# A transformer block with routed experts: batch 1's scores from SBUF as float32 products, and turns of routed rows in float32r words

## The chip, the cores and the metric

The kernel runs on one core of a Trainium2 chip. What counts is the device time of one execution in microseconds (us). Engines: TensorE (PE; its weight loads are PEld), VectorE (DVE), ScalarE (ACT), GpSimd (POOL), and SyncE (SP), which here only issues DMAs.

## What is computed

Eight batches of 256 tokens with 256 features. Attention with 16 heads in 4 groups (one k and v of 16 features per group), a distance bias, output projection, residual and layer norm; then a gate picks 6 of 32 experts for each token, and the experts' and a shared network's outputs are added, with residual and layer norm.

```
q = (x @ Wq.T).reshape(B, S, G, rep, D)
k = (x @ Wk.T).reshape(B, S, G, D)
scores = jnp.einsum('bqgrd,bkgd->bgrqk', q, k) * scale + bias
attn = jax.nn.softmax(scores, axis=-1)
o = jnp.einsum('bgrqk,bkgd->bqgrd', attn, v).reshape(B, S, Hd)
x = _layernorm(x + o @ Wo.T)
...
g = jnp.einsum('td,eid->tei', xf, w11)
u = jnp.einsum('td,eid->tei', xf, w33)
act = jax.nn.silu(g) * u
y = jnp.einsum('tei,te,edi->td', act, c, w22)
shared = jax.nn.silu(xf @ sw1.T) * (xf @ sw3.T) @ sw2.T
x = _layernorm(x + y + shared)
```

## The kernel before

Every engine's program is written out in order, and semaphores tie them together.

**Attention** runs over the 8 batches (`attention_loop`, `body`). A batch has 4 groups `g` with 4 units `u` each; a unit is one score product (two heads, one block of 128 queries; 256 columns where `u` is even, 512 where it is odd). TensorE makes scores five units ahead (`scores`, L541), so batch b+1's first score stands in batch b's group 2. VectorE adds the bias and takes the maximum (`bias_max`, L1028), ScalarE the exponentials (L842), TensorE turns the probabilities (`turn_probs`, L555 and L558, three groups of four turns per `g`), ScalarE copies them, TensorE multiplies with v (`values`, L572, and its turns L578) and projects the output (L590). q, v and k of later batches are projected on the way (L505, L518, L524).

Scores come in two kinds. Batch 0's are float32 products from SBUF: ScalarE and VectorE write q to `q_first` and the two halves of k to `k_first` (parts of `x1T_all`), and GpSimd copies k into four cleared areas `k_spread`, one per group (L1462). From batch 1 on q and k are split into a high and a low part of float32r words (`split_q`, `split_k`), stored in scratch memory by SP (`store_qk`), and loaded again so that one float32r product has all pairs of parts in its 128 rows (`pack`, `q_pack`, `k_pack`). There is one scratch area and two pack buffers. A store waits until the previous batch's loads from scratch are through, a load until the stores have landed. SP's queue holds them between the loads of x, of weights and the copies of normed rows (`keep_x1`).

```
q_at, k_at = (q_first[:, pair], k_spread[g]) if b == 0 else (q_pack[par][:, 2 * g + pair], k_pack[par][:, g])
pe.matmul(SCORES[u][:, 0:2 * n], q_at[:, P * qb:P * qb + P], k_at[:, :, 0:n],
          start=True, stop=True).then_inc(scores_ready, 1)
```

**Routing**: VectorE makes the gate's choice two batches behind (`router_piece`), and GpSimd scatters each batch's rows to their experts' places in memory with twelve indirect DMAs (`dispatch`, L1454).

**Experts**: 128 slots of 128 rows. SP loads a slot's rows (`xg`), TensorE turns them in two transposes (`turn_rows`, L727: the rows are loaded as weights, the identity of 128 columns streams), ScalarE copies them, TensorE makes gate and up (`gate_up`, L737, four products of 128 columns) and down (`down`, L746, 256 columns), ScalarE and VectorE do the activation, and GpSimd scatters the result (L1469). `step(k)` on TensorE is: gate_up of slot k, turn_rows of slot k+2, down of slot k-1. A float32 product appears as two weight loads and two passes in the profile, a float32 turn or a float32r product as one.

**The end**: SP loads each token's six expert rows, TensorE sums ten tiles (L799), VectorE six (`final_add`, L1393), and ScalarE norms and stores.

Of the kernel before, what the change touches and what calls it, by code (L numbers as in the profile page):

```python
# [59 lines left out]
PACKS_BLANK = V_BLANK + 4  # L60
BIG = 3.0e38
# [54 lines left out]
def build(nc, xT, x, wq, wk, wv, wo, bias, consts, gate_w, expert_weights, sw1, sw3, sw2, out):  # L116
    ctx, early = ExitStack(), ExitStack()
    with ctx:
# [24 lines left out]
        tri = sb("tri", [P, P], BF16)  # L143
        ones_b = sb("ones_b", [P, P], BF16)
# [6 lines left out]
        xn = [sb(f"xn{i}", [P, 2, DIM]) for i in range(2)]  # L151
# [73 lines left out]
        q_first, k_first = x1T_all[:, :, 7 * SEQ:8 * SEQ], x1T_all[:, :, 2 * SEQ:3 * SEQ]  # L225
        k_spread = [x1T_all[:, :, (3 + g) * SEQ:(4 + g) * SEQ] for g in range(GROUPS)]
# [7 lines left out]
        xg_all = sb("xg_all", [P, UNROLL, ROW], F32, late)  # L234
        xg = [xg_all[:, k, :] for k in range(UNROLL)]
# [5 lines left out]
        w13_now = [t[:].rearrange("p t d -> p (t d)") for t in (xn[0], xn[1], resid)] + [w13_more[:]]  # L241
# [7 lines left out]
        xg_flat = xg_all[:].rearrange("p k n -> p (k n)")  # L249
        y_three = [xg_flat[:, 4 * DIM * i:4 * DIM * i + 3 * DIM] for i in range(2)]  # L250
# [67 lines left out]
        def packs(b):  # L318

            return 96 * ((b + 1) // 2)  # L320
# [48 lines left out]
        def _(sp):  # L369
# [5 lines left out]
            def load_xn(b, par):  # L375
                need(sp, ln_step, LN_STEPS * (b - 2) + 1)
                sp.dma_start(xn[par][:], x[bass.ds(b * SEQ, SEQ), :].rearrange("(t p) d -> p t d", p=P)
                             ).then_inc(xn_loaded[par], 16)

            def store_qk(b, par, h):  # L380


                if b > 1:
                    need_apart(sp, qk_packed[1 - par], packs(b - 1), passed)
                for c, (q_part, q_ready, k_part, k_ready) in enumerate((
                        (q_hi, q_hi_ready, k_hi, k_hi_ready), (q_lo, q_lo_ready, k_lo, k_lo_ready))):
                    sp.wait_ge(q_ready, b + 1 - c)
# [5 lines left out]
            def pack(b, par):  # L393


                need_apart(sp, qk_stored, 64 * b, passed)
                need(sp, scores_ready, 16 * (b - 1))
# [6 lines left out]
                if b < 3:  # L404
# [12 lines left out]
            store_qk(1, 1, 0)  # L417
            pack(1, 1)
# [9 lines left out]
            sp.wait_ge(pool_set_up, 5)  # L428
# [68 lines left out]
        def _(pe):  # L497
            def project_q(b, par, h):
                pe.wait_ge(xt_loaded[par], 16 * (h + 1))
                need(pe, q_hi_ready, b)  # L500
                need(pe, q_lo_ready, b - 1)
# [26 lines left out]
            def scores(b, par, h, g, u):  # L528
# [11 lines left out]
                q_at, k_at = (q_first[:, pair], k_spread[g]) if b == 0 else (q_pack[par][:, 2 * g + pair], k_pack[par][:, g])  # L540
# [40 lines left out]
            def project_out(b, par):  # L581
# [4 lines left out]
                pe.wait_ge(q_lo_ready, min(b + 3, BATCH - 1))  # L586
# [951 lines left out]
```

## Time and profile before

| what | value |
|---|---|
| median of 3 runs | 522.61 us (522.36 to 524.58) |
| the profiled execution | 523.23 us, its span 521.4 us |
| busy share PE, DVE, ACT, POOL | 88%, 70%, 61%, 45% |
| mean granted TensorE clock | 0.971 |
| chain that ended last | PE 51%, DVE 13%, DMA 11%, POOL 9%, issue 7%, ACT 6% |
| largest lines of that chain | L737 22%, L746 11%, L1454 9%, L727 5%, L1028 5% |
| on SP's queue, x28 and x14 | q_pack<-q_scratch 4.3 us to landing, k_pack<-k_scratch 6.3 us |

Times within the profile are us from the start of the span. The chain is followed back from the last instruction, at each step to what released it. Idle time stands in brackets with what ended it.

### The profile page before, as it was taken

What the parts mean: (1) busy time and instruction counts of PE and PEld (TensorE: products, weight loads), DVE (VectorE), ACT (ScalarE), POOL (GpSimd) and SP (SyncE); (2) the same over time, 40 slices, a digit from 0 to 9 for tenths busy, and PEclk for the clock granted to TensorE, in tenths of its full rate; (3) what the DMA queues carried; (4) which work ended last, traced back from release to release, by engine and by line L of the source; (5) the groups of instructions that cost most, each with busy time, mean ns of one, the idle gap of its engine ahead of it and who ended that gap; (6) DMA issues with size and microseconds to landing.
All of it is one profiled execution on the core that took longest, in us unless ns stands there. A gap on an engine that the chain in (4) does not pass through costs nothing.

```text
span 521.4 us, 13073 instructions
## 1 busy us (share of the span) xinstructions
PE 460.5 (88%) x3234; PEld 381.8 (73%) x3235; DVE 367.5 (70%) x1710; ACT 319.3 (61%) x1087; POOL 232.1 (45%) x249
## 2 busy tenths in 40 slices
PE   5968887979797888798889999999999999999983
PEld 3646666757575666544379999999999999998762
DVE  4534769797979898877267777777777777770764
ACT  2877988989888989551025655555555555552034
POOL 4000000536362637477716576666666666573000
PEclk9998998989989988999899999999999999999998
DMA  6386684859596629999759855555555555423994
GB/s 202 122 197 207 134 204 110 225 133 259 168 247 167 188 70 296 290 402 415 289 159 284 251 146 166 153 163 161 154 156 161 164 159 172 123 53 153 420 412 143
DMA packets 62692, 105.30 MB, mean 202 GB/s; under 512 B 9133, under 2 KB 45746, under 8 KB 61496
## 3 DMA queue, kind: packets, MB, share of 16 engines
q1 hardware_dynamic: 47448, 72.00, 47.0%
q0 software_dynamic: 10752, 26.13, 15.3%
q10 hardware_dynamic: 4448, 6.65, 4.2%
q8 instruction: 19, 0.31, 0.3%
q14 instruction: 25, 0.20, 0.1%
HBM read 62.20 MB, written 42.54 MB: 201 GB/s over the span
## 4 chain that ended last, share of the span: by engine, by line
PE 51%; DVE 13%; DMA 11%; POOL 9%; issue 7%; ACT 6%; SPq 1%; POOLq 0%; DVEq 0%; ACTq 0%
PE bank L737 22%; PE bank L746 11%; POOL routed L1454 9%; DVE s_neg L1028 5%; PE bank L727 5%; DMA expert_w<-expert_out 5%; ACT probs L842 4%; PE bank L505 3%; PE bank L572 2%; PE bank L541 2%; DMA k_pack<-k_scratch 2%; PE bank L524 1%; ACT pT L853 1%; DMA k_scratch<-k_lo 1%; PE bank L555 1%
## 5 line engine op out<-in xcount | busy, mean ns | idle before, releaser
L1469 POOL DMA_INDIRECT expert_out<-rows,out_row x128 | 131.5, 1028 | 81.2 <-issue 61.5
L1454 POOL DMA_INDIRECT routed<-rows,position x96 | 93.7, 976 | 155.0 <-DVE position L1192 126.6
L842 ACT ACTIVATE probs<-s_neg,m_neg 128x128 f32<-128x128 f32 (+1 forms) x256 | 114.0, 450 | 17.8 <-DVE m_neg L1028 16.3
L1028 DVE CUSTOM_DVE_ANT_0 s_neg<-bank,bias_sb 128x128 f32<-128x128 f32 (+1 forms) x256 | 79.6, 351 | 27.7 <-PE bank L541 26.3
L945 ACT ACTIVATE eg<-bank 128x128 f32<-128x128 f32 x128 | 35.5, 277 | 83.1 <-PE bank L737 81.7
L746 PE MATMUL bank<-expert_w,ea 128*128 x256 | 78.6, 389 | 2.4 <-issue 1.2
L541 PE MATMUL bank<-k_pack,q_pack 128*128 128x256 f32 x112 | 51.7, 462 | 24.3 <-DVE m_neg L1028 19.6
L737 PEld LDWEIGHTS bank<-x1T,xn 128*128 128x128 f32 x512 | 67.1, 192 | 3.6 <-issue 0.4
L737 PE MATMUL bank<-x1T,xn 128*128 128x128 f32 x512 | 67.6, 275 | 0.2 <-ACT x1T L935 0.2
L952 ACT ACTIVATE rows<-bank,pick 128x256 f32<-128x256 f32 x128 | 60.0, 468 | 2.7 <-DVE out_row L1362 2.4
L853 ACT ACTIVATE pT<-bank 128x512 f32<-128x512 f32 x96 | 55.8, 583 | 3.2 <-PE bank L555 3.2
L935 ACT ACTIVATE x1T<-bank 128x256 f32<-128x256 f32 x128 | 49.1, 384 | 6.6 <-PE bank L727 6.3
L727 PE MATMUL bank<-cst,xg_all 128*128 128x128 f32 x256 | 48.9, 273 | 1.2 <-DMA xg_all<-routed 1.2
L842 ACT ACTIVATION_READ_ACCUMULATOR probs<-s_neg,m_neg 128x1 f32 x256 | 49.7, 194 | 0.0
L1334 DVE COPY xn<-expert_w 128x512 f32 x64 | 30.1, 471 | 23.5 <-issue 22.0
L555 PE MATMUL bank<-cst,probs 128*128 128x128 f32 x256 | 41.0, 287 | 6.2 <-ACT probs L842 6.2
L541 PEld LDWEIGHTS bank<-k_pack,q_pack 128*128 128x128 f32 x112 | 22.6, 202 | 32.2 <-DVE m_neg L1028 26.5
L1345 DVE SCALAR_TENSOR_TENSOR pick_of<-xg_all,slot_e 128x12 f32<-128x12 f32 x128 | 29.2, 228 | 24.0 <-ACT eg L945 23.5
L746 PEld LDWEIGHTS bank<-expert_w,ea 128*128 128x128 f32 x256 | 38.6, 191 | 6.0 <-issue 5.4
L555 PEld LDWEIGHTS bank<-cst,probs 128*128 128x128 f32 x256 | 31.5, 146 | 13.0 <-ACT probs L842 8.6
L1349 DVE TENSOR_TENSOR ea<-bank,eg 128x128 f32<-128x128 f32 x128 | 36.2, 283 | 0.0
L737 PEld LDWEIGHTS bank<-x1T,w_more 128*128 128x128 f32 x256 | 33.6, 192 | 1.6
(169 smaller groups left out, 800.9 us busy)
## 6 DMA issues: line engine op xcount, KB each, us to landing
xg_all<-routed SPq DMA_DIRECT2D x128, 137.5 KB, 2.2
expert_w<-expert_out SPq DMA_DIRECT2D x16, 768.0 KB, 13.1
expert_w<-expert_weights SPq DMA_DIRECT2D x9, 1024.0 KB, 20.5
q_pack<-q_scratch SPq DMA_DIRECT2D x28, 256.0 KB, 4.3
routed<-empty SPq DMA_DIRECT2D x8, 550.0 KB
k_pack<-k_scratch SPq DMA_DIRECT2D x14, 256.0 KB, 6.3
expert_w<-expert_weights ACTq DMA_DIRECT2D x8, 384.0 KB, 4.3
xt<-xT SPq DMA_DIRECT2D x8, 256.0 KB
```

The costliest lines, as they stand in the source:

```text
L541: pe.matmul(SCORES[u][:, 0:2 * n], q_at[:, P * qb:P * qb + P], k_at[:, :, 0:n], start=True, stop=True).then_inc(scores_ready, 1)
L555: last = pe.transpose(pb[:, at:at + P], probs[g % 2][qb][:, r, 0:P], ident)
L727: last = pe.transpose((KV_BANK, Q_BANK)[at % 2][:, P * c:P * c + P], xg[at][:, P * c:P * c + P], ident)
L737: last = pe.matmul(S_BANK[k % 2][:, INTER * half:INTER * half + P], w13_now[k % 4][:, 2 * INTER * c + INTER * half:2 * INTER * c + INTER * ...
L746: pe.matmul(SLOT_DOWN[at % 4][:, 0:DIM], ea[at % 2][:], w2_sb[:, bass.ds(e, 1), :].rearrange("p a n -> p (a n)"), start=True, stop=True).t ...
L842: act.activation(probs[g % 2][qb][:, 2 * pair + r, :], s_neg[u][:, r, 0:n], ACT.Exp, bias=m_neg[:, u, r:r + 1], scale=-1.0, accum_out=row_ ...
L853: act.activation(dst.rearrange("p r t -> p (r t)"), T_BANK[(3 * g + j) % 2][:], ACT.Copy).then_inc(pt_copied, 1)
L935: act.activation(xgT[at % 4].rearrange("p c t -> p (c t)"), (KV_BANK, Q_BANK)[at % 2][:, 0:DIM], ACT.Copy).then_inc(xg_copied[at], 1)
L952: act.activation(ey[at], SLOT_DOWN[at % 4][:, 0:DIM], ACT.Copy, scale=pick[:, at, 0:1]).then_inc(ey_ready[at], 1)
L1028: dve.tensor_tensor_reduce(out=s_neg[u][:, r, 0:n], in0=SCORES[u][:, n * r:n * r + n], in1=bias_sb[:, REP * g + 2 * pair + r, SEQ - n:SEQ] ...
L1454: pool.indirect_dma_start(routed, bass.IndirectOffsetOnAxis(ap=position[b % ROW_BUFS][:, t, j:j + 1], axis=0), rows[b % ROW_BUFS][:, t, :] ...
L1469: pool.indirect_dma_start(expert_out, bass.IndirectOffsetOnAxis(ap=out_row[:, k:k + 1], axis=0), ey[k], None, bounds_check=TOKENS * TOPK - ...
```

## The change

Batch 1 is treated like batch 0: `q_first`, `k_first` and `k_spread` become pairs, the second of them in `x_sum`, which is cleared by GpSimd with one more memset and filled by `keep_q(1)` and `keep_k_even(1)` on ScalarE, `keep_k_odd(1)` on VectorE, and four more copies on GpSimd. Batch 1's stores and loads through scratch are gone, and counts of semaphores are set back by one batch. The load of batches 2 and 3 waits for no scores, since both pack buffers are fresh. The slots' rows `xg_all` are declared as float32r words, the identity is cast once into `ident_r`, and the turns write float32r words. `xn0` and `xn1` become one tile, and the final sums' buffers `y_three` move from `xg_all` to `x1T_all` and `xn_both`.

```diff
-        xn = [sb(f"xn{i}", [P, 2, DIM]) for i in range(2)]
+        xn_both = sb("xn_both", [P, 2, 2, DIM])
+        xn = [xn_both[:, i] for i in range(2)]
+        ident_r = sb("ident_r", [P, P], F32R)
...
-        q_first, k_first = x1T_all[:, :, 7 * SEQ:8 * SEQ], x1T_all[:, :, 2 * SEQ:3 * SEQ]
-        k_spread = [x1T_all[:, :, (3 + g) * SEQ:(4 + g) * SEQ] for g in range(GROUPS)]
+        q_first = [x1T_all[:, :, 7 * SEQ:8 * SEQ], x_sum[:, 14:16]]
+        k_first = [x1T_all[:, :, 2 * SEQ:3 * SEQ], x_sum[:, 4:6]]
+        k_spread = [[x1T_all[:, :, (3 + g) * SEQ:(4 + g) * SEQ] for g in range(GROUPS)],
+                    [x_sum[:, 6 + 2 * g:8 + 2 * g] for g in range(GROUPS)]]
...
-        xg_all = sb("xg_all", [P, UNROLL, ROW], F32, late)
-        xg = [xg_all[:, k, :] for k in range(UNROLL)]
+        xg_all = sb("xg_all", [P, UNROLL, ROW], F32R, late)
+        xg_r = [xg_all[:, k, :] for k in range(UNROLL)]
+        xg = [t.bitcast(F32) for t in xg_r]
...
-        y_three = [xg_flat[:, 4 * DIM * i:4 * DIM * i + 3 * DIM] for i in range(2)]
+        y_three = [f_flat[:, 3072:3072 + 3 * DIM], xn_both[:].rearrange("p i t d -> p (i t d)")[:, 0:3 * DIM]]
...
-            return 96 * ((b + 1) // 2)
+            return 96 * (b // 2)
...
-                if b > 1:
+                if b > 2:
                     need_apart(sp, qk_packed[1 - par], packs(b - 1), passed)
...
-                need_apart(sp, qk_stored, 64 * b, passed)
-                need(sp, scores_ready, 16 * (b - 1))
+                need_apart(sp, qk_stored, 64 * (b - 1), passed)
+                if b > 3:
+                    sp.wait_ge(scores_ready, 16 * (b - 1))
...
             load_xt(2, 0)
-            store_qk(1, 1, 0)
-            pack(1, 1)
...
-                if b == 0 and u == 0:
-                    pe.wait_ge(q_hi_ready, 1)
-                    pe.wait_ge(pool_set_up, 5 + ROW_BUFS + g + 1)
+                if b < 2 and u == 0:
+                    pe.wait_ge(q_hi_ready, b + 1)
+                    pe.wait_ge(pool_set_up, 6 + ROW_BUFS + GROUPS * b + g + 1)
...
-                    last = pe.transpose((KV_BANK, Q_BANK)[at % 2][:, P * c:P * c + P],
-                                        xg[at][:, P * c:P * c + P], ident)
+                    last = pe.transpose((KV_BANK, Q_BANK)[at % 2][:, P * c:P * c + P].bitcast(F32R),
+                                        xg_r[at][:, P * c:P * c + P], ident_r[:])
...
+            pe.wait_ge(set_up, SET_UP)
             for k in range(2):
                 turn_rows(k, Turn(pe, 0), 0)
...
             for u in range(4):
                 exps(0, 0, 0, u)
-            split_q(1)
+            keep_q(1)
             copy_v(0, 0)
-            split_k(1)
+            keep_k_even(1)
...
+            dve.tensor_copy(ident_r[:], ident).then_inc(set_up, 1)
...
-            split_q(1)
-            split_k(1)
+            keep_k_odd(1)
...
+            pool.memset(x_sum[:, 6:14], 0.0).then_inc(pool_set_up, 1)
...
-            pool.wait_ge(pool_set_up, 5 + ROW_BUFS)
-            pool.wait_ge(k_lo_ready, 1)
-            for g in range(GROUPS):
-                at = slice(2 * HD * g, 2 * HD * g + 2 * HD)
-                pool.tensor_copy(k_spread[g][at], k_first[at]).then_inc(pool_set_up, 1)
+            pool.wait_ge(pool_set_up, 6 + ROW_BUFS)
+            for b in range(2):
+                pool.wait_ge(k_lo_ready, b + 1)
+                for g in range(GROUPS):
+                    at = slice(2 * HD * g, 2 * HD * g + 2 * HD)
+                    pool.tensor_copy(k_spread[b][g][at], k_first[b][at]).then_inc(pool_set_up, 1)
```

How instructions stand, before and after, at three places. SP's queue from batch 2's load of x (`xt`) on, before (`q_hi`, `k_hi`, `q_lo`, `k_lo` are the parts to be stored):

```order
L372 DMA xt<-xT 128x2x256
L388 DMA q_scratch<-q_hi 8x16x512
L391 DMA k_scratch<-k_hi 4x32x256
L388 DMA q_scratch<-q_lo 8x16x512
L391 DMA k_scratch<-k_lo 4x32x256
L402 DMA q_pack<-q_scratch 32x4x512 x4
L407 DMA k_pack<-k_scratch 64x4x256 x2
L377 DMA xn<-x 128x2x256 x2
L421 DMA wo_sb<-wo 128x512
```

and after:

```order
L377 DMA xt<-xT 128x2x256
L382 DMA xn_both<-x 128x2x256 x2
L425 DMA wo_sb<-wo 128x512
L426 DMA gw_sb<-gate_w 128x64
L427 DMA sw_sb<-sw 128x512
L428 DMA sw_sb<-sw 128x512
L429 DMA sw_sb<-sw 128x512
L433 DMA routed<-empty 128x275
L377 DMA xt<-xT 128x2x256
L393 DMA q_scratch<-q_hi 8x16x512
```

Batch 1's six issues of rows are gone from between the loads, ten DMAs in all, and the loads of x, the weights and the empty rows stand directly behind `xt`, ahead of batch 2's first store (the last row).

TensorE behind batch 0's first values, where batch 1's scores alternate with the turns of batch 0's probabilities, before:

```order
L541 MATMUL bank<-k_pack,q_pack 128x512
L555 MATMUL bank<-cst,probs 128x128 x4
L541 MATMUL bank<-k_pack,q_pack 128x256
L555 MATMUL bank<-cst,probs 128x128 x4
L541 MATMUL bank<-k_pack,q_pack 128x512
L558 MATMUL bank<-cst,probs 128x128 x4
```

and after:

```order
L545 MATMUL bank<-x_sum 128x512
L559 MATMUL bank<-cst,probs 128x128 x4
L545 MATMUL bank<-x_sum 128x256
L559 MATMUL bank<-cst,probs 128x128 x4
L545 MATMUL bank<-x_sum 128x512
L562 MATMUL bank<-cst,probs 128x128 x4
```

The order is the same; the scores read `x_sum` in place of the packs, and are float32 products.

TensorE in the slots' loop: gate_up, the two turns, the expert's address, down; before:

```order
L737 MATMUL bank<-x1T,xn 128x128 x4
L727 MATMUL bank<-cst,xg_all 128x128 x2
L746 REGISTER_ALU x2
L746 ISA
L746 MATMUL bank<-expert_w,ea 128x256
```

and after:

```order
L741 MATMUL bank<-x1T,xn_both 128x128 x4
L731 MATMUL bank<-ident_r,xg_all 128x128 x2
L750 REGISTER_ALU x2
L750 ISA
L750 MATMUL bank<-expert_w,ea 128x256
```

Nothing moves; the turns read the float32r identity.

## Rows read from the trace of the kernel before

**Rows 1.** First line of the page

```profile
span 521.4 us, 13073 instructions
```

**Rows 2.** Busy time by stretch, the start of the attention stage

```profile
core 0: us, PE busy (x) PEld busy (x) DVE busy (x) ACT busy (x) POOL busy (x), PEclk, DMA share, GB/s
17.98:33.72 15.74, 15.63 (x81) 11.01 (x79) 8.79 (x50) 14.38 (x54) 0.00 (x0) 1.00 0.53 134
33.72:38.43 4.71, 0.16 (x2) 0.00 (x0) 0.65 (x4) 2.32 (x10) 0.00 (x0) 0.82 1.12 252
38.43:61.90 23.47, 20.67 (x161) 15.87 (x161) 13.16 (x69) 17.92 (x68) 0.00 (x0) 0.89 0.70 183
```

**Rows 3.** Chain in order of time: start us, us, what

```profile
20.62 7.31 DMA k_scratch<-k_lo
...
30.48 7.91 DMA k_pack<-k_scratch
...
48.67 1.73 PE bank L505 x8
50.40 0.23 PE bank L541
...
51.07 0.84 PE bank L518 x8
51.91 0.92 PE bank L524 x4
52.83 0.12 PE bank L541
52.94 1.44 PE bank L572 x32
```

**Rows 4.** Timeline of TensorE: start us, us, engine, line, tiles, count, idle before

```profile
38.43 0.58 PE L541 MATMUL bank<-k_pack,q_pack 128*128 128x256 f32 x1 [4.55 <-DMA k_pack<-k_scratch]
...
57.63 1.89 PE L590 MATMUL bank<-wo_sb,attn_T 128*128 128x256 f32 x8
```

**Rows 5.** Timeline of TensorE, one slot in the middle of the loop

```profile
381.10 1.05 PE L737 MATMUL bank<-x1T,xn 128*128 128x128 f32 x8
381.99 0.38 PE L727 MATMUL bank<-cst,xg_all 128*128 128x128 f32 x2
382.21 0.60 PE L746 MATMUL bank<-expert_w,ea 128*128 x2
382.64 1.05 PE L737 MATMUL bank<-x1T,xn 128*128 128x128 f32 x8
```

**Rows 6.** Timeline of TensorE, two of the last slots, which turn nothing

```profile
466.99 1.05 PE L737 MATMUL bank<-x1T,resid 128*128 128x128 f32 x8
...
468.32 0.94 PE L737 MATMUL bank<-x1T,w_more 128*128 128x128 f32 x7
```

**Rows 7.** Costliest groups of the page: GpSimd's scatters

```profile
L1454 POOL DMA_INDIRECT routed<-rows,position x96 | 93.7, 976 | 155.0 <-DVE position L1192 126.6
```

**Rows 8.** Timeline of TensorE, scores and turns of batch 0

```profile
19.71 0.60 PE L541 MATMUL bank<-x1T_all 128*128 128x256 f32 x2
20.14 0.60 PE L555 MATMUL bank<-cst,probs 128*128 128x128 f32 x4
20.58 1.02 PE L541 MATMUL bank<-x1T_all 128*128 128x512 f32 x2
21.44 0.60 PE L558 MATMUL bank<-cst,probs 128*128 128x128 f32 x4
```

**Rows 9.** Timeline of VectorE: the low half of batch 2's k

```profile
31.02 0.42 DVE L1015 TENSOR_TENSOR k_lo<-bank,k_hi 128x256 fp32r<-128x256 f32 x1
```

**Rows 10.** Timeline of TensorE's weight loads: two float32 turns after a wait

```profile
266.58 0.14 PEld L727 LDWEIGHTS bank<-cst,xg_all 128*128 128x128 f32 x1
...
266.63 0.14 PEld L727 LDWEIGHTS bank<-cst,xg_all 128*128 128x128 f32 x1
```

**Rows 11.** Timeline of TensorE's weight loads: a float32r score after a wait

```profile
56.73 0.19 PEld L541 LDWEIGHTS bank<-k_pack,q_pack 128*128 128x128 f32 x1 [1.00 <-DVE m_neg L1028]
56.87 0.58 PEld L558 LDWEIGHTS bank<-cst,probs 128*128 128x128 f32 x4
```

More of the change, by code:

```diff
@@ L60 @@
 PACKS_BLANK = V_BLANK + 4
+SET_UP = PACKS_BLANK + 5
 BIG = 3.0e38
@@ L240, in build @@
         w13_more = sb("w13_more", [P, 2 * INTER * KC], F32, late)
-        w13_now = [t[:].rearrange("p t d -> p (t d)") for t in (xn[0], xn[1], resid)] + [w13_more[:]]
+        w13_now = [t.rearrange("p t d -> p (t d)") for t in (xn[0], xn[1], resid[:])] + [w13_more[:]]
         ea = [sb(f"ea{i}", [P, INTER], F32, late) for i in range(2)]
@@ L539, in scores @@
                 n = (qb + 1) * P
-                q_at, k_at = (q_first[:, pair], k_spread[g]) if b == 0 else (q_pack[par][:, 2 * g + pair], k_pack[par][:, g])
+                q_at, k_at = (q_first[b][:, pair], k_spread[b][g]) if b < 2 else (q_pack[par][:, 2 * g + pair], k_pack[par][:, g])
                 pe.matmul(SCORES[u][:, 0:2 * n], q_at[:, P * qb:P * qb + P], k_at[:, :, 0:n],
@@ L896, in body, with keep_q, keep_k_even @@
                             copy_x1t(b - 1, o, h - 1 + par)
-            act.wait_ge(kv_projected, 1)
-            act.wait_ge(cst_loaded, 16)
-            act.activation(k_first[:, 0, :], KV_BANK[:, 0:SEQ], ACT.Copy, scale=cst[:, C_HALF:C_HALF + 1]
-                           ).then_inc(k_hi_ready, 1)
-            act.wait_ge(q_projected, 1)
-            act.activation(q_first, Q_BANK[:].rearrange("p (m t) -> p m t", m=2), ACT.Copy, scale=QSCALE
-                           ).then_inc(q_hi_ready, 1)
+            def keep_q(b):
+                act.wait_ge(q_projected, b + 1)
+                act.activation(q_first[b], Q_BANK[:].rearrange("p (m t) -> p m t", m=2), ACT.Copy, scale=QSCALE
+                               ).then_inc(q_hi_ready, 1)
+            def keep_k_even(b):
+                act.wait_ge(kv_projected, b + 1)
+                act.activation(k_first[b][:, 0, :], KV_BANK[:, 0:SEQ], ACT.Copy, scale=cst[:, C_HALF:C_HALF + 1]
+                               ).then_inc(k_hi_ready, 1)
+            act.wait_ge(cst_loaded, 16)
+            keep_k_even(0)
+            keep_q(0)
             for u in range(4):
                 exps(0, 0, 0, u)
-            split_q(1)
+            keep_q(1)
             copy_v(0, 0)
-            split_k(1)
+            keep_k_even(1)
             attention_loop(act, body)
@@ L1066, in ln_stats @@
                 dve.tensor_tensor(resid[:].rearrange("p t d -> p (t d)"), Q_BANK[:],
-                                  xn[par][:].rearrange("p t d -> p (t d)"), ALU.add).then_inc(ln_step, 1)
+                                  xn[par].rearrange("p t d -> p (t d)"), ALU.add).then_inc(ln_step, 1)
                 dve.wait_ge(ln_step, n + 1)
@@ L1231, in body, with keep_k_odd @@
                             invert(b, par, 1)
-            dve.wait_ge(k_hi_ready, 1)
-            dve.tensor_scalar(k_first[:, 1, :], KV_BANK[:, 0:SEQ], cst[:, C_HALF + 1:C_HALF + 2], None,
-                              ALU.mult).then_inc(k_lo_ready, 1)
+            def keep_k_odd(b):
+                dve.wait_ge(k_hi_ready, b + 1)
+                dve.tensor_scalar(k_first[b][:, 1, :], KV_BANK[:, 0:SEQ], cst[:, C_HALF + 1:C_HALF + 2], None,
+                                  ALU.mult).then_inc(k_lo_ready, 1)
+            keep_k_odd(0)
             for u in range(4):
                 bias_max(0, 0, u)
-            split_q(1)
-            split_k(1)
+            keep_k_odd(1)
             attention_loop(dve, body)
```

23 lines of the change are left out of this document (11 added, 12 removed).

## The prediction

> **What bounds the kernel now.** I read the page's chain of waits first, then that chain in order of time, then the busy time of stretches, then single rows of TensorE. The span is 521.4 us [rows 1] of an execution that took 523.23 us; the median of the runs is 522.61, so 0.62 below it. All sums are differences, taken from 522.61 at the end. Two places matter.
>
> The start. TensorE is busy 15.63 of 15.74 us while batch 0's scores run as float32 products from SBUF, and then 0.16 of 4.71 us: it has nothing to do until batch 1's operands are back from memory [rows 2]. The chain passes through that trip: 7.31 us until the last half of k has landed in its scratch, 7.91 us until k_pack is filled [rows 3], and batch 1's first score starts at 38.43 after 4.55 us of idle [rows 4]. The granted clock is 0.82 in the gap's stretch and 0.89 in the next one [rows 2]: after the idle time TensorE drops to its 1.2 GHz level and runs its first work there.
>
> The slots. 128 slots follow each other in a fixed pattern on TensorE: gate and up products 0.89 us, the two turns of routed rows 0.22, the down product 0.43, in all 1.54 [rows 5]. TensorE has no idle time in these rows. The last slots have no turns left to make, and there gate_up follows gate_up after 1.33 [rows 6]. So down to 1.33 us no other engine and no transfer holds the pattern up, and what a turn gains or loses goes into the time in full.
>
> Between the two places the shift made at the start has to survive. GpSimd's scatters wait for VectorE's positions in all but a few of their waits (126.6 of 155.0 us) [rows 7], positions come from attention, and the slots start when the last scatter is in. So an attention that is earlier by so much starts the slots earlier by as much.
>
> **The change part by part, first the start.** Batch 1's first score needs, after the change, q_first[1], k_first[1] and GpSimd's four spread copies of k, all made from projections that stand ahead of the scores that begin at 17.98 [rows 2]; they are ready over ten microseconds ahead of 33.7, so the wait is gone. In its place stands TensorE's own work. A float32 score costs 0.43 us with 256 columns and 0.86 with 512: the starts 19.71 to 20.14 and 20.58 to 21.44 [rows 8]. The four turns of probabilities between them take 0.44. The same scores in float32r words take 0.12 and 0.23 [rows 3]. Batch 1 has 8 of each, so TensorE gets 8 x 0.31 + 8 x 0.63 = 7.5 us more work.
>
> The stretch to sum is the one from batch 1's first score to batch 2's first, now 38.43 to 61.90. At full clock it holds: scores 8 x 0.43 + 8 x 0.86 = 10.3; twelve groups of four turns at 0.44 = 5.3; q of batch 3 1.73, v 0.84 and k 0.92 [rows 3]; values twice, 2 x 1.44 [rows 3] and their turns, 2 x 0.2; the output projection, 1.7 (eight passes like those of q) [rows 3, 4]. Together 24.1 us. It can begin at 33.7, where the gap now begins [rows 2], and so would end at 57.8 without any stall. Batch 0 shows that this mix runs nearly without stalls (15.63 of 15.74). I add 0.2 for the places where batch 1 has what batch 0 lacks (norm and layer norm on VectorE), which gives 58.0 in place of 61.90: **minus 3.9 us**; with ScalarE following a little closer behind TensorE afterwards I take minus 4.0.
>
> Who is late next: ScalarE is busy 17.92 us in that stretch, VectorE 13.16 [rows 2]. It ends batch 0's work near 36 (2.32 us of it after 33.72), so with 17.92 more it would be through by 54, ahead of TensorE's 58; TensorE is the bound in batch 1, and from batch 2 on all is as before. Bounds: no better than minus 5.2 (the sum, and another microsecond if ScalarE's lag vanishes), no worse than minus 1.4, if the 2.8 us of idle that the stretch has now (23.47 less 20.67) came back on top of the sum.
>
> Batch 2's trip is now the first. SP loses ten issues of batch 1 (four stores, six loads) and comes to batch 2's stores as soon as its halves are there; the last is made by VectorE at 31.02 to 31.44 [rows 9]. With 7.31 and 7.91 us for the legs and some 2 us of issues between them it lands near 49, needed at 58.0. Nine microseconds of cover; without it each microsecond late is one lost. Batch 3 needs the scratch that batch 2's loads free at 49; its own trip then lands near 66, and its first score is above 75. The loads of x, wo and the shared weights stand ahead of these stores in SP's queue, as the change moves them forward; they wait for nothing that is late, so they only share the transfer engines with the bias.
>
> Edits at nothing: VectorE's cast of the identity is one short instruction before a wait for the first projection; GpSimd's clearing of x_sum is of the size of that of x1T_all and is over before the first copy; its four copies for batch 1 run while it waits for positions anyway; keep_q and keep_k replace four split instructions by three on ScalarE and VectorE. The final sums' new buffers carry the same instructions. If TensorE's wait for the identity mattered it would be once, before the first slot, 250 us after it is met.
>
> **The turns.** 126 of the 128 pairs stand in the pattern. Per pair there are three intervals of 0.11: last gate_up product to first turn, first to second, second to down. What an interval is set by can be read where TensorE starts from rest. Of two float32 turns the second's weight load starts 0.05 to 0.06 after the first's [rows 10], so a turn's load is that short, and its interval of 0.11 is its product. Of a float32r score, the next load starts 0.14 after its own [rows 11]: that is its load. Its product is fast: 256 columns more cost 0.11 [rows 3], so 128 columns take 0.05.
>
> The trace has no float32r turn. Its product should be the 0.05. Its load lies between 0.05 (a float32 turn's) and 0.14 (a float32r score's). I take 0.08: nearest to the turn's, plus the 0.02 to 0.03 by which a float32r load exceeds the 0.11 of a float32 product. Then first to second turn shrinks from 0.11 to 0.08. The third interval keeps 0.11, since the down product's float32 weights must be loaded behind the second turn, and that takes as long as in any gate_up pair. The first keeps 0.11, plus up to 0.02 for the change of kind that the scores show (0.12 for 0.11 of columns); I take 0.01. Net minus 0.018 per slot, **minus 2.3 us** in 126. Bounds: load 0.05 and no extra, minus 0.05, minus 6.3 us; load 0.13 in the first two intervals, plus 0.04, plus 5.0 us.
>
> The Trainium skill speaks against this part ("TensorE: Matmul & The Clock Gate", on LDWEIGHTS): a load of 128 columns takes 128/1.2 = 107 ns whatever it holds. By that rule a turn stays load-bound at 0.11 and the term is zero. The trace does not agree for a float32 turn [rows 10].
>
> Sum: 522.6 - 4.0 - 2.3 = **516.3 us**.
>
> **The rivals.**
> 1. Turns don't change: the interval stays at 0.11 because the load, not the product, sets it, or because a float32r turn streams its identity as slowly as a float32 one. For it: that interval equals a gate_up load. Against: [rows 10]. 522.6 - 4.0 = 518.6. Chance 0.18.
> 2. Turns at the best bound: 522.6 - 4.0 - 6.3 = 512.3. Chance 0.11.
> 3. Batch 1 is bound by VectorE and ScalarE after all, because a float32 score lengthens each hand-over to VectorE by 0.6 us in a three-bank rotation; the stalls come back: 522.6 - 1.4 - 2.3 = 518.9. Batch 0 speaks against it. Chance 0.09.
> 4. Float32r loads of 0.13: 522.6 - 4.0 + 5.0 = 523.6. Chance 0.06.
> 5. Batch 2's trip is over nine microseconds late (bias and weights in its way), and a gap of the old kind opens one batch later: at a gap of 4, 520.3 or above. Chance 0.03.
> 6. The other side: a float32r turn does not have its load pulled ahead, and each turn costs load plus product, 0.13 + 0.05 = 0.18 in place of 0.11. That is 0.14 per slot, 17.6 us, and 536.2 in all. It decides as soon as a slot takes 0.052 more than 1.54 (then 6.6 us eat the start's 4.0 and 2.6 more). Against it: behind a float32 turn a float32r score costs hardly more than its columns [rows 3]. Chance 0.03.
>
> The forecast has the remaining 0.50. **Numbers.** A measurement of this kernel tells 0.5%, 2.6 us, from no change. Faster means below 520.0: the forecast, rivals 1 and 2, most of 3, together 0.86, less 0.02 for the unforeseen: 0.84. Same takes 4, 5 and the rest of 3: 0.11. Slower 0.05. The range reaches from the best turns, 511.5, over rivals 1 and 3 and their spread to 521.0.
>
> **What would show it.** Right: no idle of TensorE near 34 us, its clock full there, batch 2's first score near 58, and slots that start 4 us earlier; batch 2's k_pack landed near 49. Slot pattern near 1.52 with 0.20 for the turns, of which the saving lies between first and second. Wrong: a wait for k_pack ahead of batch 2; TensorE idle in batch 1 while VectorE finishes a maximum; a slot of 1.54 or more.

## The result, and the profile after

The changed kernel takes 520.57 us (median of 10 runs, 518.32 to 523.72), the kernel before in the same rounds 523.7. The ratio is 0.9936, interval 0.9908 to 0.9964: **3.3 us less** (1.9 to 4.8), where 6.3 were forecast. The profiled execution took 520.44 us, with a span of 518.6.

**The start** first. Busy time by stretch, changed kernel, the stretches of [rows 2]:

```profile
core 0: us, PE busy (x) PEld busy (x) DVE busy (x) ACT busy (x) POOL busy (x), PEclk, DMA share, GB/s
17.98:33.72 15.74, 15.54 (x79) 11.03 (x78) 8.62 (x49) 13.85 (x52) 2.62 (x5) 1.00 0.49 153
33.72:38.43 4.71, 4.71 (x51) 3.10 (x50) 2.89 (x14) 4.07 (x17) 0.00 (x0) 1.00 0.43 120
38.43:61.90 23.47, 23.36 (x173) 16.65 (x171) 14.18 (x78) 20.35 (x77) 0.00 (x0) 1.00 0.60 141
```

The gap is gone: TensorE is busy 4.71 of 4.71 us where it was busy 0.16, at full clock in both stretches. Its timeline at batch 1's first score and at batch 2's:

```profile
34.27 0.60 PE L545 MATMUL bank<-x_sum 128*128 128x256 f32 x2
34.80 1.51 PE L576 MATMUL bank<-pT,v_sb 128*32 128x256 f32 x32
...
58.71 0.60 PE L562 MATMUL bank<-cst,probs 128*128 128x128 f32 x4
59.07 0.36 PE L545 MATMUL bank<-k_pack,q_pack 128*128 128x256 f32 x1
```

Batch 2's first score stands at 59.07 with no wait ahead of it, against 61.90 [rows 2]. The last issue for its k_pack begins at 43.1, and the next batches' loads of it land 6.6 to 7.7 us after their issue, so this one lands near 50 (an estimate).

**The slots.** TensorE in the changed kernel, two ordinary slots and then one behind a read of the expert word:

```profile
378.76 1.05 PE L741 MATMUL bank<-x1T,xn_both 128*128 128x128 f32 x8
379.57 0.37 PE L731 MATMUL bank<-ident_r,xg_all 128*128 128x128 f32 x2
379.78 0.66 PE L750 MATMUL bank<-expert_w,ea 128*128 x2
380.28 1.05 PE L741 MATMUL bank<-x1T,xn_both 128*128 128x128 f32 x8
381.09 0.37 PE L731 MATMUL bank<-ident_r,xg_all 128*128 128x128 f32 x2
381.30 0.67 PE L750 MATMUL bank<-expert_w,ea 128*128 x2
381.80 1.05 PE L741 MATMUL bank<-x1T,resid 128*128 128x128 f32 x8
382.61 0.36 PE L731 MATMUL bank<-ident_r,xg_all 128*128 128x128 f32 x2
383.26 0.69 PE L750 MATMUL bank<-expert_w,ea 128*128 x2 [0.29 <-DVE ea L1363]
383.79 1.05 PE L741 MATMUL bank<-x1T,w_more 128*128 128x128 f32 x8
```

The ordinary slot is 1.52 us from gate_up to gate_up, against 1.54 [rows 5]. The third is 1.99: 0.65 us lie between the start of its turns and that of its down product, where 0.21 do in the others. VectorE at the same place:

```profile
380.53 0.28 DVE L1363 TENSOR_TENSOR ea<-bank,eg 128x128 f32<-128x128 f32 x1
380.85 0.17 DVE L1366 TENSOR_REDUCE pick<-pick_of 128x2 f32<-128x12 f32 x1
380.97 0.22 DVE L1376 SCALAR_TENSOR_TENSOR out_row<-pick,again,xg_all 128x1 int32<-128x1 f32 x1
381.92 0.67 DVE L1348 COPY xn_both<-expert_w 128x512 f32 x1 [0.73 <-issue]
382.51 0.21 DVE L1359 SCALAR_TENSOR_TENSOR pick_of<-xg_all,slot_e 128x12 f32<-128x12 f32 x1
382.64 0.28 DVE L1363 TENSOR_TENSOR ea<-bank,eg 128x128 f32<-128x128 f32 x1
```

Here VectorE reads the next expert word (`word_of`): one number that holds the expert names of four slots, which it needs to know whose weights to copy. It shows as 0.73 us of "issue" ahead of the copy. It is register work, which the profile doesn't count as busy; the trace has it as a load (0.31), register operations and their check, at line 1343. The copy then takes 0.67 us instead of 0.43. So ea, which the down product needs, comes 2.11 us after the last one, over a slot's 1.52, and the down product is late. The kernel before did the same with the same durations. TensorE there, and VectorE there:

```profile
384.19 1.05 PE L737 MATMUL bank<-x1T,resid 128*128 128x128 f32 x8
385.08 0.38 PE L727 MATMUL bank<-cst,xg_all 128*128 128x128 f32 x2
385.60 0.69 PE L746 MATMUL bank<-expert_w,ea 128*128 x2
386.13 1.05 PE L737 MATMUL bank<-x1T,w_more 128*128 128x128 f32 x8
```

```profile
384.25 0.67 DVE L1334 COPY xn<-expert_w 128x512 f32 x1 [0.73 <-issue]
384.84 0.21 DVE L1345 SCALAR_TENSOR_TENSOR pick_of<-xg_all,slot_e 128x12 f32<-128x12 f32 x1
384.98 0.28 DVE L1349 TENSOR_TENSOR ea<-bank,eg 128x128 f32<-128x128 f32 x1
```

That slot took 1.94, with 0.52 from its turns to its down product. What the turns saved around it was waited for there instead.

Each eight slots of the loop have two such reads. In the kernel before the two slots take 1.94 to 1.98 and 1.57 to 1.72 us from gate_up to gate_up, in the changed one 1.99 to 2.05 and 1.62 to 1.78. In the 80 slots that are measured next, the longer of the two is each time the one whose copy took longer than its 0.43, but for the loop's first, which has 0.98 of issue instead. In the long ones ea comes 2.06 to 2.14 us after the last one, in the others 1.83 to 1.85. So the read alone makes a slot a little too long, and the read with the long copy makes it much too long. The first 24 slots stand ahead of the loop. From the seventh on, their reads show 0.51 to 0.57 of issue and no copy behind them is long:

```profile
286.51 0.43 DVE L1348 COPY xn_both<-expert_w 128x512 f32 x1 [0.52 <-issue]
```

ea comes there after 1.61 to 1.67 us, and the slots take their 1.52 and 1.54: ahead of the loop the read costs no time. Over 80 slots of the loop, from the down product of slot 24 to that of slot 104, TensorE's timeline has in the kernel before

```profile
306.71 0.38 PE L746 MATMUL bank<-expert_w,ea 128*128 x1
...
435.00 0.38 PE L746 MATMUL bank<-expert_w,ea 128*128 x1
```

and in the changed kernel

```profile
304.50 0.45 PE L750 MATMUL bank<-expert_w,ea 128*128 x1
...
432.31 0.45 PE L750 MATMUL bank<-expert_w,ea 128*128 x1
```

128.29 against 127.81: a fifth of them would be 25.66 and 25.56 us for sixteen slots. A saving of 0.10 stands where 16 x 0.026 = 0.41 should (0.026 is measured below, without the word). This measure, **us per sixteen slots**, is used for all kernels below, always between the same two down products.

**Between attention and slots** the two profiles differ by something that the change didn't do. From the last scatter to the first sent row it is 11.44 us before (261.15 to 272.59) and 13.66 after (256.46 to 270.12). The granted clock there is, in the changed kernel and then in the one before:

```profile
256.40:270.10 13.70, 8.58 (x54) 7.80 (x52) 5.56 (x20) 2.90 (x9) 0.97 (x1) 0.75 0.51 138
```

```profile
261.10:272.60 11.50, 10.11 (x65) 8.40 (x65) 7.37 (x25) 2.86 (x9) 0.98 (x2) 1.00 0.55 151
```

It goes with no single edit. In the 14 profiled executions the clock there is full in two, the kernel before and the same without word reads (11.4 us both), 0.87 in two (12.7) and 0.74 to 0.77 in ten (13.3 to 14.8), among them the kernel before with its word moved (13.9) and that with only the turns changed (14.0). In the two at full clock TensorE idled 1.1 to 1.2 us ahead of the first turns, in the others 2.7 to 5.0. All eight kernels with the changed start are among those below full clock; whether the earlier start has a part in that is open. It explains most of why the profiles are only 2.8 us apart though the last scatter is 4.7 earlier. Single waits of TensorE for routed rows also come early in the slots, at a different place in each kernel (here [0.73 <-DMA xg_all<-routed] at 282.94, in a slot of 2.63).

### The profile page after: what moved, and what is told of

Read it like the earlier page. It is cut to its first block, busy times and chain, and to the rows that moved or that the text cites. A ratio compares the mean times of both kernels' runs of the same rounds, so it can differ in the third digit from the quotient of the medians.

```text
span 518.6 us, 13097 instructions
## 1 busy us (share of the span) xinstructions
PE 460.6 (89%) x3250; PEld 381.1 (73%) x3251; DVE 366.9 (71%) x1710; ACT 319.5 (62%) x1087; POOL 236.3 (46%) x254
## 4 chain that ended last, share of the span: by engine, by line
PE 55%; DVE 14%; DMA 8%; issue 7%; POOL 7%; ACT 6%; SPq 1%; DVEq 0%; POOLq 0%; ACTq 0%
PE bank L741 21%; PE bank L750 12%; POOL routed L1469 7%; DVE s_neg L1040 6%; DMA expert_w<-expert_out 5%; PE bank L545 4%; ACT probs L847 4%; PE bank L731 3%; PE bank L509 3%; PE bank L559 3%; PE bank L576 2%; DMA xg_all<-routed 2%; PE bank L528 2%; ACT pT L858 1%; PE bank L522 1%
## 5 line engine op out<-in xcount | busy, mean ns | idle before, releaser
L847 ACT ACTIVATE probs<-s_neg,m_neg 128x128 f32<-128x128 f32 (+1 forms) x256 | 114.0, 450 | 13.9 <-DVE m_neg L1040 12.7
L750 PE MATMUL bank<-expert_w,ea 128*128 x256 | 85.8, 417 | 4.2 <-DVE ea L1363 3.1
L741 PEld LDWEIGHTS bank<-x1T,xn_both 128*128 128x128 f32 x512 | 68.3, 195 | 3.7 <-issue 0.5
L741 PE MATMUL bank<-x1T,xn_both 128*128 128x128 f32 x512 | 69.2, 279 | 0.1
L545 PE MATMUL bank<-k_pack,q_pack 128*128 128x256 f32 x96 | 44.3, 461 | 19.8 <-DVE m_neg L1040 19.8
L731 PE MATMUL bank<-ident_r,xg_all 128*128 128x128 f32 x256 | 47.4, 268 | 5.7 <-DMA xg_all<-routed 5.7
L1348 DVE COPY xn_both<-expert_w 128x512 f32 x64 | 30.0, 471 | 24.5 <-issue 23.3
L545 PEld LDWEIGHTS bank<-k_pack,q_pack 128*128 128x128 f32 x96 | 19.2, 200 | 26.8 <-DVE m_neg L1040 26.1
L731 PEld LDWEIGHTS bank<-ident_r,xg_all 128*128 128x128 f32 x256 | 32.7, 144 | 6.4 <-issue 5.4
```

The source lines that it names most:

```text
L731: last = pe.transpose((KV_BANK, Q_BANK)[at % 2][:, P * c:P * c + P].bitcast(F32R), xg_r[at][:, P * c:P * c + P], ident_r[:])
L741: last = pe.matmul(S_BANK[k % 2][:, INTER * half:INTER * half + P], w13_now[k % 4][:, 2 * INTER * c + INTER * half:2 * INTER * c + INTER * ...
L750: pe.matmul(SLOT_DOWN[at % 4][:, 0:DIM], ea[at % 2][:], w2_sb[:, bass.ds(e, 1), :].rearrange("p a n -> p (a n)"), start=True, stop=True).t ...
L847: act.activation(probs[g % 2][qb][:, 2 * pair + r, :], s_neg[u][:, r, 0:n], ACT.Exp, bias=m_neg[:, u, r:r + 1], scale=-1.0, accum_out=row_ ...
```

## The experiments

In the diffs, names are those of the kernel. The ratios are to the kernel before, run on the same chip in the same rounds (its medians there were 524.4 to 524.7 us, and 523.7 for the changed kernel's), so times of different rows compare best by their ratios: 0.001 is 0.5 us.

| kernel | median us | ratio (interval) | sixteen slots |
|---|---|---|---|
| before | 522.61 (3 runs) | 1 | 25.66 |
| changed | 520.57 | 0.9936 (0.9908 to 0.9964) | 25.56 |
| turns only | 523.71 | 0.9978 (0.9947 to 1.0009) | 25.55 |
| batch 1 only | 521.26 | 0.9932 (0.9903 to 0.9960) | 25.66 |
| word first, changed | 518.26 | 0.9880 (0.9842 to 0.9917) | 25.21 |
| word first, before | 523.35 | 0.9985 (0.9954 to 1.0016) | 25.52 |
| one turn, before | 519.26 | 0.9909 (0.9877 to 0.9940) | 25.13 |
| no word, changed | 513.81 | 0.9803 (0.9768 to 0.9837) | 24.28 |
| no word, before | 518.00 | 0.9899 (0.9861 to 0.9937) | 24.69 |
| word mid, changed | 522.04 | 0.9958 (0.9928 to 0.9987) | 25.95 |
| scores doubled | 522.41 | 0.9962 (0.9939 to 0.9986) | 25.55 |
| word third, changed | 518.62 | 0.9883 (0.9845 to 0.9921) | 25.17 |
| word third, before | 522.02 | 0.9951 (0.9925 to 0.9977) | 25.25 |
| word twice, changed | 538.01 | 1.0266 (1.0232 to 1.0301) | 27.79 |

### The two parts apart

Turns only, on the kernel before (with ident_r, and the buffers of y_three moved as in the change):

```
-                                        xg[at][:, P * c:P * c + P], ident)
+                                        xg_r[at][:, P * c:P * c + P], ident_r[:])
```

> The kernel before with only its slots' turns in float32r words (and the buffers that this needs). The prediction's theory (a turn's saving counts in full, minus 0.018 to 0.028 in each of 126 slots): minus 2.3 to minus 3.5 us against before. Theory of VectorE's word (every fourth slot VectorE reads the expert word, and the down product behind it waits for VectorE, so that what the turns save around it is given back): minus 0.3 to minus 1 us, the ordinary slot at 1.52 but the turn of eight at 12.76 to 12.80. If the long slot of 2.59 us that waits for routed rows in the changed kernel comes from the turns, it is here too.

Measured: minus 1.2 us (from minus 2.8 to plus 0.5), sixteen slots 25.55. The ordinary slot is 1.52 here as well, and eight slots take 12.78. The slots are as the theory of VectorE's word says; the time alone, whose interval reaches from before's time to the prediction's 2.3 less, doesn't choose. Single early waits come here too, so they need no early start.

Batch 1 only, the changed kernel with that edit taken back:

> The changed kernel with its slots' turns in float32 words again, so only batch 1's scores differ from before. All theories: first slot near 263.3 and minus 3.9 us from it, if the slots that follow take the same time as before (201.9 from the first gate_up to the last). If the slot of 2.59 us comes from the earlier start and not from the turns, it is here too and the gain is about 3 us; then this kernel is as fast as the changed one or slower by less than 1 us.

Measured: minus 3.6 us (2.1 to 5.1), sixteen slots 25.66 as before. The gain of the whole change, 3.3, is the start's within the uncertainty. But the first slot began at 265.95 and not near 263.3: attention after batch 2's first score takes a microsecond or two more or less from execution to execution (its last scatter starts at 259.33, the changed kernel's at 256.46).

### Is TensorE the bound in batch 1?

On the changed kernel:

```
+                if b == 1 and qb == 0:
+                    pe.matmul(SCORES[u][:, 0:2 * n], q_at[:, P * qb:P * qb + P], k_at[:, :, 0:n],
+                              start=True, stop=True)
```

> The changed kernel in which each of batch 1's eight scores with 256 columns is computed twice (the second overwrites the first). The start's theory (after the change TensorE is the bound in batch 1, and what it gains or loses there moves the slots): 8 x 0.43 = 3.4 us later at batch 2's first score, at the last scatter and at the end, plus 3.4 us against the changed kernel. The rival that ScalarE and VectorE bound batch 1: plus 0 to 1 us.

TensorE's timeline there:

```profile
33.57 0.60 PE L546 MATMUL bank<-x_sum 128*128 128x256 f32 x2
34.00 0.59 PE L548 MATMUL bank<-x_sum 128*128 128x256 f32 x2
...
61.00 0.60 PE L565 MATMUL bank<-cst,probs 128*128 128x128 f32 x4
61.36 0.36 PE L548 MATMUL bank<-k_pack,q_pack 128*128 128x256 f32 x1
```

Each doubled score costs its 0.43 more. From batch 1's first score to batch 2's it is 27.79 us, 3.0 more than the changed kernel's 24.80, of 3.4 expected; the six other kernels with the changed start have 24.80 there too. So TensorE bounds batch 1. The whole time doesn't settle it: by the ratios it is plus 1.4 us (they are uncertain by 1.2 and 1.5), short of the expected 3.4, and the last scatter came 2.0 later, which is less than the 3.7 by which it differs among the kernels without doubled scores (255.64 to 259.33).

### VectorE's word

First its place. On the changed kernel and on the one before:

```
+                if turn.exists(k, 4) and k % PACKED == 0:
+                    held["word"] = word_of(turn.turn * (UNROLL // PACKED) + k // PACKED + 1)
                 if turn.exists(k, 0):
                     turn.wait(dve, e_silu, k, 0)
...
                 if turn.exists(k, 4):
-                    if k % PACKED == 0:
-                        held["word"] = word_of(turn.turn * (UNROLL // PACKED) + k // PACKED + 1)
```

> The changed kernel with VectorE's read of the next expert word moved to the beginning of its slot, ahead of the wait for the silu, so that it no longer stands between a slot's row names and the next slot's product. Theory of VectorE's word: the two long slots in each turn of eight shrink, by 0.1 to 0.5 us each, so minus 1.5 to minus 10 us against the changed kernel. Theory that TensorE's own word or the loop's branch makes them long: no change within 0.5 us.

> The kernel before with the same move of VectorE's word. Theory of VectorE's word: a gain too, but a smaller one than on the changed kernel (its turns are longer, so less is left to shrink), and the difference between the two kernels with the word first grows from 3.2 us toward 3.9 + 2.3 to 3.5 = 6 to 7 us. The other theories: no change, and the difference stays 3.2.

Measured: minus 6.3 us and minus 0.8 against before, so 5.5 between the two (the intervals, some 2 us each way, are wide), where 3.3 are between the kernels without the move. Sixteen slots: 25.21 and 25.52. The same edit is worth 0.35 per sixteen slots with float32r turns and 0.14 with float32 ones. This agrees with a second holder, of which TensorE hides more when its turns are long; but the pair with the word in the third slot, below, doesn't repeat the difference. With the word first the changed kernel is 2.9 us faster than without the move, by the ratios; nothing here was faster and still computed everything.

Then its absence. VectorE copies a fixed expert (the gate and up products are those of the wrong experts), so the read of the word goes, and with it the register operations that take each slot's expert out of it. TensorE still reads its own words, for the down products:

```
-                e = dve.snap((word >> (5 * (s % PACKED))) & (EXPERTS - 1), min_val=0, max_val=EXPERTS - 1)
+                e = s
```

> The changed kernel where VectorE copies the weights of a fixed expert in each slot instead of the one in the word (the gate and up products are then of the wrong experts), so VectorE has no word to read and nothing to work out of it. Theory of VectorE's word: sixteen slots take 24.4 to 24.7 us instead of 25.5, minus 5 to minus 7 us against the changed kernel. If TensorE's own word or the branch is the cause: minus 1 us or less.

> The same edit on the kernel before (same part left out of the computation). Theory of VectorE's word: minus 4 to minus 6 us against before, and the two kernels without a word lie 3.9 + 3.5 = 7 us apart, since float32r turns then save their 0.028 us in nearly every slot. Theory of a fixed bound per turn of eight that has nothing to do with VectorE: they stay 3 to 4 us apart.

Every slot of the loop now takes what only the ordinary ones took. The 80 slots, without the word, in the changed kernel and in the one before:

```profile
304.72 0.45 PE L750 MATMUL bank<-expert_w,ea 128*128 x1
...
426.12 0.45 PE L750 MATMUL bank<-expert_w,ea 128*128 x1
```

```profile
306.11 0.38 PE L746 MATMUL bank<-expert_w,ea 128*128 x1
...
429.57 0.38 PE L746 MATMUL bank<-expert_w,ea 128*128 x1
```

121.40 and 123.46 us: 1.518 and 1.543 per slot, and 24.28 and 24.69 per sixteen. So TensorE's own word and the loop's branch, which both kernels keep, aren't what made the slots long. The turns' saving stands whole, 0.026 in each, 0.41 per sixteen. From the first sent row to the last it is 192.50 and 195.85, so 3.3 us for all slots, where 3.5 were expected and the kernels with the word differ by 0.3 (the first 24 slots hold some 0.9 us more of waits for routed rows in the changed kernel's profile than in that of the one before; without them it would be 1.2). The whole kernels are 10.3 and 5.3 us below the kernel before, 4.2 apart by their medians and 5.0 by their ratios, not 7, so of the start's 3.9 only one to two show in this pair. In their profiles the last scatter is 2.6 us earlier (257.83 for 260.42), and 2.1 of that is lost again ahead of the first sent row, where the granted clock is 0.75 in the one and 1.00 in the other (13.5 and 11.4 us). What TensorE waits for ahead of the down product, as a group of the page, in the changed kernel, without the word, and with each word read twice:

```profile
L750 PE MATMUL bank<-expert_w,ea 128*128 x256 | 85.8, 417 | 4.2 <-DVE ea L1363 3.1
```

```profile
L750 PE MATMUL bank<-expert_w,ea 128*128 x256 | 85.1, 414 | 0.6 <-DVE ea L1363 0.6
```

```profile
L750 PE MATMUL bank<-expert_w,ea 128*128 x256 | 86.5, 420 | 20.6 <-DVE ea L1363 20.0
```

The last is of this kernel, the changed one with a second, unused read:

```
                     if k % PACKED == 0:
+                        word_of(turn.turn * (UNROLL // PACKED) + k // PACKED + 1)
                         held["word"] = word_of(turn.turn * (UNROLL // PACKED) + k // PACKED + 1)
```

> The changed kernel in which VectorE reads each word twice, at its old place (the second result is used). Theory of VectorE: a read costs about 0.7 us of its time, the slot behind it is already late, so nearly all of it is paid: 0.6 to 0.7 us in 26 slots, plus 15 to 19 us. If VectorE's word is covered by TensorE's work: no change.

Measured: 1.0266 against the changed kernel's 0.9936, plus 17.3 us. VectorE's timeline in it:

```profile
323.05 0.43 DVE L1348 COPY xn_both<-expert_w 128x512 f32 x1 [1.35 <-issue]
329.97 0.43 DVE L1348 COPY xn_both<-expert_w 128x512 f32 x1 [1.42 <-issue]
```

1.35 to 1.42 us in place of 0.70 to 0.73: a read costs 0.6 to 0.7. Sixteen slots grow by 2.23, which is 0.56 for each of the four reads. Nearly all of what is added is paid, in the size expected. This run adds nothing but reads, so reads alone are enough to lengthen slots; the second one does so ahead of the loop as well.

### One turn less

```
-                for c in range(KC):
+                for c in range(1):
                     last = pe.transpose((KV_BANK, Q_BANK)[at % 2][:, P * c:P * c + P],
```

> The kernel before with only the first of a slot's two turns (the second half of each routed row is not turned, so its part of the gate and up products is computed on old words). The prediction's theory that a slot is held by TensorE alone: 0.11 less in each of 126 slots, minus 13.7 us. Theory of VectorE: the ordinary slots shorten to about what VectorE takes for one (its rows end 1.3 us apart), but the slots behind a word or a loop's end grow by what the others save; the turn of eight shrinks from 12.8 only to VectorE's own sum, near 12.2, so minus 4 to minus 9 us.

Measured: minus 4.8 us (3.1 to 6.4) where the prediction's theory wants 13.7. Most slots take 1.43 to 1.45 (0.10 less), but the two in each eight that have a word read take 2.05 to 2.17 and 1.78 to 1.80, so that sixteen slots save 0.53 of 1.76 (eight take 12.6, where 12.2 was expected). Here a saving four times the change's is taken back by two thirds at the same places. The prediction's premise, that nothing but TensorE holds the slots, is refuted for the kernel before.

### Other places for the word: two misses

On the changed kernel, read in the second and sixth slot and held in a register until needed:

```
+                    if k % PACKED == 0:
+                        held["word"] = held["next"]
+                    if k % PACKED == 1 and turn.exists(k, 7):
+                        held["next"] = word_of(turn.turn * (UNROLL // PACKED) + (k + 3) // PACKED + 1)
```

> The changed kernel in which VectorE reads the next word in the second and sixth slot of each turn of eight, where no branch or new turn's counts stand, and holds it until the first and fifth. Theory of VectorE (word, branch and counts add up in one slot and exceed the slack that the down product leaves): the slot of 2.0 us shrinks to 1.6 and the others grow by 0.1 at most, so minus 3 to minus 6 us against the changed kernel, and 0 to 3 us below the one with the word first. Theory that the word's place is of no account: no change against the changed kernel.

Measured: 25.95 per sixteen, more than the changed kernel's 25.56, and 1.2 us more in the whole by the ratios (within their uncertainty), where a gain of 3 to 6 was expected. Many of the word slots look like this, TensorE first and VectorE second:

```profile
330.18 0.36 PE L731 MATMUL bank<-ident_r,xg_all 128*128 128x128 f32 x2
330.84 0.69 PE L750 MATMUL bank<-expert_w,ea 128*128 x2 [0.30 <-DVE ea L1363]
```

```profile
329.45 0.71 DVE L1348 COPY xn_both<-expert_w 128x512 f32 x1 [0.80 <-issue]
330.08 0.21 DVE L1359 SCALAR_TENSOR_TENSOR pick_of<-xg_all,slot_e 128x12 f32<-128x12 f32 x1
```

So the branch is not needed to make a long slot: a read and a long copy do without it.

At the beginning of the third and seventh slot, ahead of the wait for the silu, on the changed kernel and on the one before:

```
+                if k % PACKED == 2 and turn.exists(k, 6):
+                    held["next"] = word_of(turn.turn * (UNROLL // PACKED) + (k + 2) // PACKED + 1)
                 if turn.exists(k, 0):
```

> The changed kernel in which VectorE reads the next word at the beginning of the third and seventh slot of each turn of eight, ahead of the wait for the silu, and holds it until the fifth and first. Theory of VectorE, as the runs so far sharpen it (a word read costs little in its idle time before the silu, and much behind the row's name or together with the branch): sixteen slots in 24.5 to 24.9 us, minus 4 to minus 7 us against the changed kernel and minus 1 to minus 4 against the one with the word first. If only the amount of VectorE's work counts and not its place, as the kernel with the word in the middle left possible: within 1 us of the one with the word first.

> The same move of the word on the kernel before, with float32 turns and batch 1's trip. Theory of VectorE: sixteen slots in 24.8 to 25.2 us, 0.3 to 0.4 above the changed kernel with the same move, so that the turns' saving is there again (2.5 to 3.3 us in the slots), and 6 to 7 us between the two in all.

Measured: minus 6.1 and minus 2.6 us against before, 3.6 between them, not 6 to 7. Sixteen slots are 25.17 and 25.25: no gain over the word first on the changed kernel, which is what was expected if only the amount of VectorE's work counted; and the turns' saving is mostly gone again (0.08 of 0.41). That a read early in a slot is cheaper than one behind the row's name holds for both kernels in both early places (25.17 to 25.52 against 25.56 to 25.95). So the place counts too. Why one early place suits one kernel and not the other isn't settled.

## Why the prediction was half right

- **The start: right in mechanism, right in size within the uncertainty.** Minus 4.0 was forecast. With batch 1 alone it is minus 3.6 (2.1 to 5.1). As forecast, there is no wait at 34, the clock is full, TensorE has no idle time, VectorE and ScalarE are through in time, and k_pack is in near 50, for a forecast of 49. The length of the stretch was not quite: in this profile batch 2's first score is 2.8 earlier, not 3.9. The stretch itself took 24.8 instead of the 24.1 summed (0.4 of it where two scores follow each other directly, at 39.98, and take 1.66 for the 1.29 of the sum; the rest in tenths ahead of the value products), and it began at 34.27 instead of 33.7, since all of this execution runs 0.4 us behind: its first q projection took 3.45 us. Rivals 3 and 5 didn't come.
- **The turn's own price: right in sign, under by a third.** Forecast 1.52 and minus 0.018 per slot; measured 1.518 and minus 0.026 (no word, both kernels). Its parts were wrong: the saving came out of other intervals than the one that it was put in. By the two timelines of TensorE (in the changed kernel's trace 374.85, 374.88, 375.02, 375.08 for the last gate_up product, the two turns and the down product; before 381.88, 381.99, 382.10, 382.21), the three intervals went from 0.11, 0.11, 0.11 to 0.03, 0.14, 0.06. The second, in which the saving was to be, grew; the first and third shrank; and the down product's two halves stand 0.07 further apart. The prediction had taken the 0.05 to 0.06 between two loads from rest [rows 10] for a float32 turn's load, and so the 0.11 of the interval for its product; in the slots the loads of the two float32 turns begin 0.11 apart, and those of the two float32r turns too. The Trainium skill's rule for a load of 128 columns, 107 ns ("TensorE: Matmul & The Clock Gate", LDWEIGHTS), agrees with these 0.11. Rival 1's no change at all doesn't follow from such loads: the gain came at the changes between kinds of product. Rivals 1, 2, 4 and 6 fall with the 0.026.
- **The step that failed:** "down to 1.33 us no other engine and no transfer holds the pattern up, and what a turn gains or loses goes into the time in full". It was read off ordinary slots in the middle and off the last ones [rows 5, 6]. Neither kind has a read of a word: the ordinary slots lie between two reads, and the last slots have no expert left to read or copy. The kernel before had a slot of 1.94 to 1.98 and one of 1.57 to 1.72 in every eight of the 80 slots, and an average slot of 1.60 (25.66 / 16), not 1.54. The 0.06 between the two figures was VectorE's. Of the 0.41 that the turns save in sixteen slots of the loop, 0.31 went into longer waits for ea. An estimate for all: 24 slots ahead of the loop at 0.026 and 102 at 0.10 / 16 make 1.2 to 1.3 us of the 3.2 that the turns are worth. Turns only gave 1.2 (from minus 2.8 to plus 0.5).
- **The sum** thus was to be 522.6, less 3.6 to 4.0, less 1.2, so 517.4 to 517.8, and 519.3 is what the ratio gives for the kernel before's 522.61 (517.8 to 520.7).

The remaining 1.5 to 1.9 us aren't explained one by one. They are about the uncertainty of each ratio; the stretch between attention and slots can hold up to 2.2 of them, and waits for routed rows early in the slots 0.9. Single executions differ by more: the ten runs of the changed kernel lie between 518.32 us at a mean granted clock of 0.976 and 523.72 at 0.967.

## What to carry to other kernels

Before a saving per iteration is multiplied by the iterations, divide a long stretch by its count and compare it with the single iteration that was read: 25.66 for sixteen against 16 x 1.54 = 24.6 told here that another engine holds some of them. Look then at an in-order engine's "issue" ahead of an instruction: it can be time in which the engine does register work that no busy share shows (VectorE was 70% busy in the kernel before and still held slots up), and it hits the one slot where it stands. The test that settles it is cheap: take the suspected work away in both kernels and look whether the difference comes back in full.

## What the runs showed of the hardware

- **A copy of VectorE is long when it begins in the middle of GpSimd's issue of an indirect transfer.** GpSimd and then VectorE in the changed kernel, first a long copy, then a short one:

```profile
381.35 0.98 POOL L1485 DMA_INDIRECT expert_out<-rows,out_row  x1 [0.40 <-issue]
```

```profile
381.92 0.67 DVE L1348 COPY xn_both<-expert_w 128x512 f32 x1 [0.73 <-issue]
...
383.34 0.43 DVE L1348 COPY xn_both<-expert_w 128x512 f32 x1
```

  The first begins 0.57 us after GpSimd's issue did. Of the copies in the changed kernel's slots, those that begin 0.54 to 0.79 us after an issue began (14 of them) all end 1.23 to 1.24 after it, whether they then lasted 0.69, 0.67, 0.57 or 0.45; those that begin at 0.48 or before, or at 0.89, take their 0.43. It looks as if they waited until 0.81 after the issue's beginning and then ran their 0.43. The kernel before shows the same (13 copies, the same 1.23 to 1.24). The Trainium skill ("GPSIMD Engine Reference", Specifications) has GpSimd and VectorE share their SBUF interfaces, with contention for VectorE's two-port modes; the fixed end agrees with a copy held off by GpSimd, but no run here took the issue away, so that this is the cause stays argued. It adds up to 0.27 us behind a word's 0.73 in the longer of the two word slots.
- **TensorE's granted clock between attention and slots** is 1.00 in the profiles of the kernel before and of that without word, 0.87 in two and 0.74 to 0.77 in ten others with the same work there; the stretch takes 11.4 us at the first, 12.7 at the second and 13.3 to 14.8 at the last. In the two at full clock TensorE was at its 1.2 GHz level earlier, from 251.7 and 250.2 us on, where a shared product took 5.37 us for 3.67, and then idled only 1.1 to 1.2 us ahead of the first turns; in the changed kernel it idled 5.0 and fell to that level in this idle time, at 259.7. It goes with no single edit tried here.
